# First relation layer: relation weights applied to the gathered rows before the matrix products

## The diff under test

The layer gets a function of its own. VectorE copies each gathered row eight times, multiplied by its eight relation weights (`widen`: 16 features become 128). TensorE turns each of a group's eight edge columns by itself and multiplies it with one stacked weight of 128 x 32, which also adds over the relations. ScalarE copies two banks of 512 columns in each group, and VectorE copies the finished sums out (`take`). The padded weight wpad2 is gone; the phase pad2 becomes two parts inside the layer's block: one load that the layer waits for, and the rest, which the second relation layer waits for.

```diff
+    @block.scalar
+    def _(act):
+        for n, t, g in groups:
...
+            nc.scalar.copy(keep[:, n * P:(n + 1) * P], rows_ps[:, 0:P]).then_inc(kept, 1)
+            wait(act, bank_full, n)
+            for b in range(2):
+                act.wait_ge(turned, 2 * n + b + 1)
+                nc.scalar.copy(spread_t[:, 512 * b:512 * (b + 1)], spread_ps[:, b, :]).then_inc(copied, 1)
+
+    @block.tensor
+    def _(pe):
+        for n, t, g in groups:
+            pe.wait_ge(selected, n + 1)
+            wait(pe, kept, n)
+            nc.tensor.transpose(rows_ps[:, 0:P], packed[:, g, :], s["ident"][:]).then_inc(h_turned, 1)
+            pe.wait_ge(widened, n + 1)
+            for b in range(2):
+                wait(pe, copied, 2 * (n - 1) + b + 1)
+                for m in range(4):
+                    k = 4 * b + m
+                    last = nc.tensor.transpose(spread_ps[:, b, m * P:(m + 1) * P], spread[:, n % 2, k * P:(k + 1) * P], s["ident"][:])
+                last.then_inc(turned, 1)
+            wait(pe, summed, n - 1)
+            for k in range(GROUP):
+                if k % 4 == 0:
+                    pe.wait_ge(copied, 2 * n + k // 4 + 1)
+                last = nc.tensor.matmul(sum_ps(n)[:, k * fout:(k + 1) * fout], spread_t[:, k * P:(k + 1) * P], weight[:],
+                                        start=True, stop=True)
+            last.then_inc(bank_full, 1)
...
+        def widen(n, t, g):
+
+            dve.wait_ge(selected, n + 1)
+            wait(dve, turned, 2 * (n - 1))
+            nc.vector.tensor_tensor(
+                spread[:, n % 2, :].rearrange("p (k r f) -> p k r f", r=RELS, f=fin),
+                packed[:, g, :].rearrange("p (k f) -> p k f", f=fin).unsqueeze(2).to_broadcast([P, GROUP, RELS, fin]),
+                turn_weights[:, g * GROUP:(g + 1) * GROUP, :].unsqueeze(3).to_broadcast([P, GROUP, RELS, fin]),
+                ALU.mult).then_inc(widened, 1)
+
+        def take(n):
+            dve.wait_ge(bank_full, n + 1)
+            nc.vector.tensor_copy(msgs[:, n * GROUP:(n + 1) * GROUP, 0:fout],
+                                  sum_ps(n).rearrange("p (k f) -> p k f", f=fout)).then_inc(summed, 1)
+
         for n, t, g in groups:
...
+            last_turn, last = t == TURNS - 1, n == len(groups) - 1
+            if last:
+                take(n - 1)
+                tail_scans(dve, paced, scans, summed, n, fout)
             if g == 0:
...
+                wait(dve, widened, n)
+                relation_weights(nc, dve, weighed, s, *relation, hot, turn_weights, t)
+                dve.wait_ge(weighed, 2 * t + 2)
+            select(n, t, g)
+            widen(n, t, g)
+            if n > 0 and not last:
+                take(n - 1)
+            if g == 0:
+                wait(dve, summed, n)
+            scans.slot(dve, t, g, RING - 1 if last_turn else RING)
+        take(len(groups) - 1)
...
-            wpad = t("wpad2", [P, 8, 256])
+            w["rel1"] = t("w_rel1", [P, F2])
...
-            pad_phase(nc, "pad2", [wpad[:], w["root1"][:], w["root2"][:], w["rel"][:]],
...
+                wide = pad_part(st, block, nc, "pad2", [w["root1"][:], w["root2"][:], w["rel"][:]],
+                                [(w["rel1"][:], d["L2_gnn_W1"].rearrange("r i o -> (r i) o"))])
+
+                @block.tensor
+                def _(pe):
+                    pe.wait_ge(*wide)
+
+                scans2, after = relation_message_part(st, block, nc, s, "msg2", tables["h2"][0:NODES, :], by_dst, w["rel1"], (kind, inverse),
+                                                      kept, places, first, shared, slots_else)
+                narrow = pad_part(st, block, nc, "pad3", [],
...
+                @block.tensor
+                def _(pe):
+                    pe.wait_ge(*narrow)
```

More of the change, by code:

```diff
@@ L960, in relation_weights, with message_part @@
     dve.wait_ge(sem, 2 * t + 2)
-def message_part(st, block, nc, s, name, table, fin, o, wpad, weights, terms, fout, msgs, out_ps, relation=None, keep=None,
-                 next_gather=None, shared=None, ready=None, else_table=None):
+def message_part(st, block, nc, s, name, table, fin, o, wpad, weights, terms, fout, msgs, out_ps, ready):
     per = P // fin
@@ L977, in message_part @@
     rows_t = ph.sb("rows_t", [P, nt, P])
[L978 to L985, removed]
+    rows, prod = ph.sb("rows", [P, RING, GROUP * width]), ph.sb("prod", [P, 2, 512])
+    rows_ps = ph.ps("rows_ps", [P, 512])
     turned, copied = ph.sem("turned"), ph.sem("copied")
     bank_full, scaled, summed, tick = ph.sem("bank_full"), ph.sem("scaled"), ph.sem("summed"), ph.sem("tick")
[L988 to L991, removed]
+    paced = ph.sem("paced")
     scans = Scans(ph, nc, o, msgs, fout)
     ring, gather = s["ring"], o["gather"]
-    by_edge = lambda g: rows[:, g, :].rearrange("p (k f) -> p k f", f=width)
     groups = [(RING * t + g, t, g) for t in range(TURNS) for g in range(RING)]
@@ L998, in _ @@
     def _(pool):
-        if ready is not None:
-            pool.wait_ge(ready, 1)
-            pool.sem_inc(tick, 1)
+        pool.wait_ge(ready, 1)
+        pool.sem_inc(tick, 1)
         for n, t, g in groups:
             if t > 0:
[L1005 to L1010, removed]
+                pool.wait_ge(turned, n - RING + 1)
                 pool.sem_inc(tick, 1)
@@ L1022, in _ @@
         for n, t, g in groups:
-            if next_gather is not None:
-                ring.done(act, g, 16 * GROUP * (t + 1))
-                nc.scalar.copy(next_gather[:, n * GROUP:(n + 1) * GROUP], by_edge(g)[:, :, fin]).then_inc(placed, 1)
             act.wait_ge(turned, n + 1)
-            if keep is not None:
-                nc.scalar.copy(keep[:, n * P:(n + 1) * P], rows_ps[:, 0:P]).then_inc(kept, 1)
             wait(act, bank_full, nb * n)
@@ L1035, in _ @@
         for n, t, g in groups:
[L1036 to L1039, removed]
+            ring.done(pe, g, 16 * GROUP * (t + 1))
             wait(pe, copied, n)
-            if keep is not None:
-                wait(pe, kept, n)
             for m in range(nt):
-                last = nc.tensor.transpose(rows_ps[:, m * P:(m + 1) * P], packed[:, g, m * P:(m + 1) * P], s["ident"][:])
+                last = nc.tensor.transpose(rows_ps[:, m * P:(m + 1) * P], rows[:, g, m * P:(m + 1) * P], s["ident"][:])
             last.then_inc(turned, 1)
@@ L1054, in _ @@
                 last.then_inc(bank_full, 1)
[L1056 to L1062, removed]
+    @block.vector
+    def _(dve):
+        for n, t, g in groups:
+            if g == 0:
+                wait(dve, summed, nb * n)
+            last_turn = t == TURNS - 1
+            if last_turn and g == RING - 1:
+                tail_scans(dve, paced, scans, summed, nb * n, fout)
+            for b in range(nb):
+                m = nb * n + b
+                col = n * GROUP + b * cpb
+                dve.wait_ge(bank_full, m + 1)
+                wait(dve, summed, m - 1)
+                p = prod[:, m % 2, :].rearrange("p (c r o) -> p c r o", r=terms, o=fout)
+                nc.vector.tensor_tensor(
+                    p, out_ps[:, b, :].rearrange("p (c r o) -> p c r o", r=terms, o=fout),
+                    weights[:, col:col + cpb, :].unsqueeze(3).to_broadcast([P, cpb, terms, fout]),
+                    ALU.mult).then_inc(scaled, 1)
+                dve.wait_ge(scaled, m + 1)
+                nc.vector.tensor_reduce(msgs[:, col:col + cpb, 0:fout], p.rearrange("p c r o -> p c o r"),
+                                        AX, ALU.add).then_inc(summed, 1)
+                scans.slot(dve, t, g * nb + b, nb * (RING - 1 if last_turn else RING))
+        dve.wait_ge(summed, nb * RING * TURNS)
+        for f in range(fout):
+            scans.scan(dve, TURNS, f)
@@ new lines, in message_part, with relation_message_part, _ @@
+    ring.end_phase(range(RING), 16 * GROUP * TURNS)
+    return scans
+def relation_message_part(st, block, nc, s, name, table, o, weight, relation, keep, places, msgs, shared, else_table):
+    fin, fout, width = F, F2, F + 1
+    ph = Part(st, name)
+    by_group = lambda a, w: shared["rows"][:, a:a + RING * GROUP * w].rearrange("p (g w) -> p g w", g=RING)
+    rows, packed = by_group(0, width), by_group(RING * GROUP * width, fin)
+    hot, turn_weights = shared["hot"], shared["weights"]
+    others = ph.sb("others", [P, 2, BODY * fin])
+    spread = ph.sb("spread", [P, 2, GROUP * RELS * fin])
+    spread_t = ph.sb("spread_t", [P, GROUP * P])
+    rows_ps, spread_ps = shared["last_ps"], shared["out_ps"][:, 0:2, :]
+    sum_ps = lambda n: shared["out_ps"][:, 2 + n % 2, 0:GROUP * fout]
+    others_in = [ph.sem(f"others_in{b}") for b in range(2)]
+    mixed, selected, widened, turned, copied = (ph.sem(n) for n in ("mixed", "selected", "widened", "turned", "copied"))
+    h_turned, kept, placed, bank_full, summed = (ph.sem(n) for n in ("h_turned", "kept", "placed", "bank_full", "summed"))
+    weighed, paced, tick = ph.sem("weighed"), ph.sem("paced"), ph.sem("tick")
```

(90 more changed lines are left out.)

## The computation

```python
def _rgcn_layer(x, src, dst, edge_type, W, root, bias):
    out = x @ root + bias
    x_src = x[src]
    for r in range(W.shape[0]):
        mask = (edge_type == r).astype(x.dtype)
        s = segment_sum(x_src * mask[:, None], dst, num_segments=x.shape[0])
        cnt = segment_sum(mask, dst, num_segments=x.shape[0])
        agg = s / jnp.clip(cnt, 1.0)[:, None]
        out = out + agg @ W[r]
    return out
h = jax.nn.relu(_rgcn_layer(x, src, dst, edge_type, W1, root1, b1))
h = _rgcn_layer(h, src, dst, edge_type, W2, root2, b2)
```

## The kernel as it stood

| quantity | value |
|---|---|
| median of 3 runs | 8302.03 us (8299.21 to 8303.11) |
| the profiled execution, its own time | 8301.86 us |
| its span in the profile | 8300.1 us |
| busy PE, DVE, ACT, POOL | 53%, 44%, 22%, 70% |
| first and last gather of the first relation layer | 4116.68 us and 4612.88 us |
| first gather of the second relation layer | 4657.26 us |

### Its profile

How to read it: one execution, slowest core, us unless ns; L and a number is a source line. 1 busy time by engine, 2 the same in 40 slices (tenths; PEclk the granted TensorE clock), 3 DMA queues, 4 the chain that set the end, 5 groups by cost and what they waited for, 6 DMA issues and landing times. The chain is left out here.

```text
span 8300.1 us, 56302 instructions
## 1 busy us (share of the span) xinstructions
PE 4392.9 (53%) x15180; PEld 2106.7 (25%) x15263; DVE 3682.4 (44%) x8115; ACT 1847.8 (22%) x3355; POOL 5831.5 (70%) x5905
## 2 busy tenths in 40 slices
PE   4644416610079999999566565003767767544000
PEld 1101104410034444444243454001323323211000
DVE  8967637730045555555378544012433434333000
ACT  5856520000022222222100011001323323211000
POOL 3776777777577777752377676777777777777775
PEclk9755558755589999999767676556888878755555
DMA  7000011000212112211111232000111111122002
GB/s 199 15 4 23 15 33 15 7 6 7 75 13 23 17 20 23 22 14 19 15 14 32 50 36 23 13 13 13 21 22 11 11 13 14 21 33 38 9 7 66
DMA packets 389843, 212.89 MB, mean 26 GB/s; under 512 B 274273, under 2 KB 372357, under 8 KB 385009
## 3 DMA queue, kind: packets, MB, share of 16 engines
q0 software_dynamic: 189216, 56.84, 8.8%
q1 hardware_dynamic: 198760, 144.99, 7.2%
q10 hardware_dynamic: 1548, 7.40, 0.2%
HBM read 107.22 MB, written 101.53 MB: 25 GB/s over the span
## 5 line engine op out<-in xcount | busy, mean ns | idle before, releaser
L2740 POOL DMA_INDIRECT prop_rows<-step,places x1176 | 1147.6, 976 | 365.7 <-issue 357.5
L2436 PE MATMUL steps_mid_ps<-late_hid,w_self 128*128 128x500 f32 x1600 | 848.3, 681 | 239.6 <-DVE late_mid L2549 237.8
L1996 PE MATMUL emlp_mid_ps<-emlp_hid,w_self 128*128 128x512 f32 x1568 | 753.2, 614 | 77.3 <-DVE emlp_msgs L2120 77.3
L1934 POOL DMA_INDIRECT t_h<-msgs,tile_write x392 | 407.2, 1039 | 386.2 <-DVE msgs L1750 198.9
L2120 DVE TENSOR_SCALAR emlp_mid<-emlp_mid_ps,w_self_b 128x512 f32<-128x512 f32 x392 | 294.3, 751 | 645.0 <-PE emlp_mid_ps L2000 409.0
L763 POOL DMA_INDIRECT sorted_once<-low_a_data,low_a_place x392 | 392.7, 1002 | 227.2 <-issue 118.9
L1945 POOL DMA_INDIRECT msgs<-t_x,tile_src x392 | 395.3, 1008 | 174.8 <-issue 119.2
L2436 PEld LDWEIGHTS steps_mid_ps<-late_hid,w_self 128*128 128x128 f32 x1600 | 350.9, 224 | 653.3 <-issue 600.9
L763 POOL DMA_INDIRECT sorted_src<-high_a_data,high_a_place x392 | 396.0, 1010 | 141.5 <-issue 118.6
L2361 POOL DMA_INDIRECT t_y<-kept,b_write_i x392 | 393.0, 1003 | 145.0 <-issue 119.2
L1399 POOL DMA_INDIRECT t_agg<-msgs,a_write_i x392 | 397.4, 1014 | 119.5 <-issue 119.5
(11 more groups left out here) (461 smaller groups left out, 10118.7 us busy)
## 6 DMA issues: line engine op xcount, KB each, us to landing
prop_rows<-step,places POOLq DMA_INDIRECT x1176
emlp_same<-same_flat SPq DMA_DIRECT2D x14, 896.0 KB, 4.4
t_y<-zero SPq DMA_DIRECT2D x8, 1487.5 KB
close_done_rows<-t_y SPq DMA_DIRECT2D x25, 476.0 KB
step<-msgs SPq DMA_DIRECT2D x18, 448.0 KB, 2.7
sorted_once<-low_a_data,low_a_place POOLq DMA_INDIRECT x392
sorted_src<-high_a_data,high_a_place POOLq DMA_INDIRECT x392
msg_rows<-t_h,a_gather POOLq DMA_INDIRECT x392
```

The source lines that it names most:

```text
L1934: pool.indirect_dma_start(out=out, out_offset=bass.IndirectOffsetOnAxis(ap=tiles[2][:, c * CHUNK + k:c * CHUNK + k + 1], axis=0), in_=resu ...
L1996: last = nc.tensor.matmul(mid_ps[:, i % 2, :], w[what][:, j, h * P:(h + 1) * P], hid[:, u % 2, j, :], start=(j == 0), stop=(kind == "m" an ...
L2436: last = nc.tensor.matmul(banks["mid"][:, h, 0:M], w["self"][:, j, h * P:(h + 1) * P], self.hid[:, u % 2, j, :], start=(j == 0), stop=(j = ...
L2740: pool.indirect_dma_start(out=rows[:, g, k * width:(k + 1) * width], out_offset=None, in_=table, in_offset=bass.IndirectOffsetOnAxis(ap=ga ...
```

## Forecast, written ahead of the run

The prediction took GpSimd's gathers to set the pace inside the layer. Savings outside them, 23.5 us in the phase ahead and 5 at the end, sum to 28.5 us, giving 8273 us, 8 times in 10 between 8261 and 8287.

## On the chip

Change in run time: -0.2%.

The kernel after takes 8284.10 us, the median of 12 runs (8276.58 to 8290.34), against 8300.51 us before: a ratio of 0.998 with a 95% interval of 0.9971 to 0.9988, so 16.4 us less by medians. One of the twelve runs before took 15429.83 us and is counted in that median; the other eleven lie between 8297.41 and 8303.11 us. The profiled execution took 8290.34 us (before 8301.86), the longest of the twelve.

The account below looks back on a forecast made before the run.

Parts of the forecast that it names:

- The loads of weights moved beside the gathers, off the path: Phase ahead of the layer, where GpSimd sits idle: loads run beside the gathers instead, so about 23.5 us go.
- A group of eight takes about 10.1 us whatever the other engines do: Inside the layer: GpSimd's 392 gathers, idle only for issue after the first, set about 10.1 us per group.
- nothing from the 48 groups in the middle: Middle of the layer: most VectorE work removed is hidden behind the gathers, so no gain expected there.
- The end of the layer: After the last gather: VectorE no longer lags, last scans done at 4638.5 instead of 4643.4, 5 us less.
- TensorE's time in each of the last two groups: Layer's tail: nine transposes and eight two-pass products at 0.3 to 0.4 us, 8.5 us of a latency near 11.
- TensorE becoming the pace: Layer's groups: 25 passes at 0.45 us, 11.3 us per group, about 8330 us; slower by over 0.2% had chance 0.07.
- The gain over 0.2%: Whole kernel: the outcome of being faster by over 0.2%, chance 0.80.

## Afterwards

### Why the prediction was half right

The kernel became faster by 16.4 us by medians, not by 28.5, because the new multiplication on VectorE made GpSimd's gathers 20.2 us longer (516.4 us from first to last instead of 496.2), which ate most of the 35.2 us that the change saved around them. With the multiplication's weights in PSUM, and nothing else changed, the gathers took 499.3 us and the kernel 8271.8 us. The kernel before with nothing but its loads moved took 8275.1 us, so the new arithmetic as first written cost some 9 us.

- **The loads of weights moved beside the gathers, off the path: 23.5 us forecast, 23.8 us measured.** Right. GpSimd sat idle through the phase ahead (27.1 us from the last scatter to the first gather, 3.3 after). The kernel before with the loads moved alone took 8275.1 us, 25.8 less than before in the same comparison, its gathers still 496.3 us.
- **"A group of eight takes about 10.1 us whatever the other engines do", and nothing from the 48 groups in the middle: this step failed.** That GpSimd waits at no semaphore behind its first gather is true in both kernels. But a gather of GpSimd can be held inside its own instruction. The widening multiplication, 1.23 us with both operands in SBUF, makes one gather in 47 of the 49 groups take 1.22 to 1.82 us instead of 0.95, and the gather then ends 0.82 to 0.84 us after the multiplication. These gathers hold 19.4 of the 20.2 us. With the multiplication cut in four pieces the gathers were 12 us longer than before instead of 20, and with one operand in PSUM 3.

The sign stood in the trace before. In its timeline:

```profile
4209.60 0.62 DVE L955 TENSOR_TENSOR layer_hot<-iota,kind 128x448 f32<-128x448 f32 x1
4210.25 0.62 DVE L958 TENSOR_TENSOR layer_weights<-layer_hot,inverse 128x448 f32<-128x448 f32 x1
4210.49 1.22 POOL L1014 DMA_INDIRECT layer_rows<-t_h,b_gather  x1 [0.30 <-issue]
4210.91 0.69 DVE L1103 TENSOR_TENSOR layer_prod<-layer_out_ps,layer_weights 128x512 f32<-128x512 f32 x1
...
4212.01 0.95 POOL L1014 DMA_INDIRECT layer_rows<-t_h,b_gather  x1 [0.30 <-issue]
```

The product of 448 columns with two SBUF operands stretches a gather to 1.22 us, again to 0.84 us past its own end (4211.71 against 4210.87), in six of the seven turns. The weighting product, with one operand in PSUM, runs four times in every group and stretches nothing: the 86 gathers that begin beside it take 0.95 to 0.97 us. The change replaced products of the second kind by one of the first kind, once in a group. The Trainium skill, page "SBUF — State Buffer", section "Who interferes with whom", says that a VectorE instruction with two SBUF inputs contends with a GpSimd instruction that reads SBUF; the traces agree, at 0.27 to 0.87 us for each of the 47 gathers held. The same section reports that a tensor_tensor did not stall DMAs in a probe, and infers why; here it did (1.28 us instead of 0.95), and the measurement decides.

- **The end of the layer: the direction was right, the size was off, 5 us forecast and 11.4 us measured.** VectorE no longer lags, as forecast: its last scans end 19.2 us after the last gather is issued, where it was 30.5. The term that was mis-sized is TensorE's time in each of the last two groups: 8.5 us forecast, from a lone transpose of 395 ns (25 passes at 0.3 to 0.4 us, which would be 7.5 to 10), 5.6 us measured (from the multiplication's end at 4619.32 to the copying out at 4624.94). In a row, eight transposes took 1.97 us and sixteen passes of 32 columns 3.6 us, 0.22 to 0.25 us each: the length of a single one is not its pace. Two such groups lie one behind the other in the tail.
- **TensorE becoming the pace, the way named to a slower kernel (about 8330 us), did not come about.** It needs about 6 us per group (0.48 for the first transpose, 1.97 and 3.6) of some 10.5, at a granted clock of 0.50 of full speed (1.2 GHz) where the busier stage before was granted 0.72.
- **The total.** The forecast was 8273 us; 8284.1 us lies inside its range of 8261 to 8287, near the upper end, and partly by luck. Two errors of opposite sign, 20.2 us too little for the gathers and 6.4 us too little saved at the end, stand behind the miss of 11 us by medians; by the traces, of which the one after is the longest of its twelve, they come to 13.8. The gain over 0.2%, given a chance of 0.80, did not come: the measured gain is 0.198%, just under that bound.

### What to carry to other kernels

When GpSimd issues indirect DMAs back to back and sets the pace, its time per issue is not a constant: look in the timeline for issues that are longer than the median, and at which VectorE instruction runs beside them. Where a VectorE product must run beside such issues, put one operand in PSUM if a bank is free (17 us of gathers here); failing that, cut it in pieces (8 us). That VectorE is idle does not make it free to move work there from TensorE: what it reads can still lengthen the work of the engine that sets the pace.

### What the runs showed that was not expected

- Whether a product held the gather beside it went by where its operands lay, not by its length or by what it wrote: 1.22 us with one operand in PSUM cost the gather nothing, 0.62 us with two in SBUF cost up to 0.45 us.
- Prefix scans, which also read two SBUF operands, went either way. In the kernel after, a row of five (1.25 us in all) left the gather at 4595.32 us at 0.95 us; with the multiplication in four pieces, a gather that began in a row of five (0.95 us in all) took 1.56 us and ended 0.82 us after the last of them, so a hold can go on through several short instructions. What decides it was not tried. The selection, at 0.29 us, stretched a gather by about 0.1 us at most, and now and then took 0.34 to 0.36 us itself beside a gather of 0.95. Why the two sides trade places was not tried.
